# A qubit-circuit embedding recast as chain sums and pair factors on VectorE, with variances and score form beside it

**Profiler page.** One profiled execution on the slowest core, in us unless ns is written; L12 is line 12 of the kernel. 1 busy time (PEld: TensorE's weight loads), 2 busy tenths in 40 slices (PEclk: granted clock), 3 DMA queues, 4 the chain that ended last, 5 costly groups with the idle time before them and its releaser, 6 DMA issues. The chain is left out here.

```text
span 436.2 us, 5619 instructions
## 1 busy us (share of the span) xinstructions
PE 258.3 (59%) x1313; PEld 174.4 (40%) x1313; DVE 202.4 (46%) x708; ACT 92.4 (21%) x189; POOL 267.2 (61%) x304
## 2 busy tenths in 40 slices
PE   0859100037361633766777510689899988989870
PEld 0645000022130322444544310367667556767650
DVE  7310599932879893477564470132323213332210
ACT  0000200001421210344343120132322221222310
POOL 5787349620089004658777773067886748888865
PEclk9999655555556555799696555699999998999995
DMA  8447000000000023111111110035554325555520
GB/s 236 75 182 249 10 0 0 0 1 2 0 0 0 2 66 150 48 44 51 48 48 48 49 50 12 14 39 61 63 59 57 43 31 61 59 64 65 55 26 0
DMA packets 28425, 22.57 MB, mean 52 GB/s; under 512 B 15722, under 2 KB 25834, under 8 KB 28075
## 3 DMA queue, kind: packets, MB, share of 16 engines
q0 software_dynamic: 13440, 7.95, 16.3%
q1 hardware_dynamic: 14956, 14.28, 10.3%
HBM read 7.26 MB, written 15.73 MB: 53 GB/s over the span
## 5 line engine op out<-in xcount | busy, mean ns | idle before, releaser
L603 POOL DMA_INDIRECT out<-string_stages,xb x72 | 112.3, 1560 | 52.5 <-DVE string_stages L1012 23.5
L1379 PE MATMUL bank_b<-string_stages,hid 128*128 x432 | 79.1, 334 | 5.6 <-DVE string_stages L1012 4.8
L1012 DVE TENSOR_SCALAR string_stages<-bank_b,xb 128x192 f32<-128x192 f32 x72 | 30.1, 418 | 106.6 <-PE bank_b L1379 71.1
L1379 PEld LDWEIGHTS bank_b<-string_stages,hid 128*128 128x128 f32 x432 | 71.8, 193 | 16.6 <-issue 16.1
L575 POOL DMA_INDIRECT routed<-rows,slot x64 | 62.4, 976 | 18.8 <-issue 18.8
L1370 PE MATMUL bank_a<-xt,up_all 128*128 128x512 f32 x108 | 52.1, 620 | 9.5 <-ACT hid L1122 8.7
L127 POOL TENSOR_TENSOR x_str<-string_stages 128x32 f32<-128x32 f32 (+2 forms) x72 | 22.1, 346 | 38.0 <-DVE string_stages L751 38.0
L1122 ACT ACTIVATE hid<-bank_a 128x384 f32<-128x384 f32 x72 | 31.6, 492 | 56.0 <-PE bank_a L1370 55.3
L472 POOL DMA_INDIRECT theta_all<-angles,ids x32 | 30.7, 958 | 12.0 <-issue 9.1
L1250 PE MATMUL bank_b<-queries_t,keys_t 32*128 32x512 f32 x64 | 25.3, 872 | 14.6 <-ACT queries_t L1053 9.5
L1370 PEld LDWEIGHTS bank_a<-xt,up_all 128*128 128x128 f32 x108 | 19.7, 196 | 32.5 <-issue 20.6
(11 more groups left out here) (231 smaller groups left out, 363.7 us busy)
## 6 DMA issues: line engine op xcount, KB each, us to landing
routed<-pad_rows SPq DMA_DIRECT2D x8, 528.0 KB, 5.1
out<-hres SPq DMA_DIRECT2D x8, 384.0 KB, 2.3
string_stages<-down_w SPq DMA_DIRECT2D x1, 2304.0 KB, 8.2
up<-up_w SPq DMA_DIRECT2D x1, 1536.0 KB
xb<-routed SPq DMA_DIRECT2D x72, 16.0 KB, 1.7
out<-string_stages,xb POOLq DMA_INDIRECT x72, 3.5
routed<-rows,slot POOLq DMA_INDIRECT x64
up<-up_w SPq DMA_DIRECT2D x1, 780.0 KB
```

The source lines that it names most:

```text
L603: pool.indirect_dma_start(out=out_rows, out_offset=bass.IndirectOffsetOnAxis(xb[:, m // STEP % RING, m % STEP, DEST:DEST + 1].bitcast(I32) ...
L1012: dve.tensor_scalar(y[:, m % STEP, :], bank_b[:, m % 2, 0:D], xb[:, m // STEP % RING, m % STEP, SHARE:SHARE + 1], None, ALU.mult).then_inc ...
L1379: mm = pe.matmul(bank_b[:, m % 2, 0:D], hid[:, m % STEP, c, :], down[:, bass.ds(first + c * D, D)], start=(c == 0), stop=(c == HC - 1))
```

**Timings so far.**

| what | value |
|---|---|
| measured time, median of 3 runs | 437.13 us (435.65 to 437.14) |
| the profiled execution | 438.11 us, span 436.2 us |
| VectorE busy | 202.4 us (46%), 708 instructions |
| GpSimd busy | 267.2 us (61%), 304 instructions |
| TensorE busy | 258.3 us (59%), 1313 matmuls |
| ScalarE busy | 92.4 us (21%), 189 instructions |
| mean granted TensorE clock | 0.774 of full speed |

**Reference program.**

```python
params = quantum_params[token_ids.reshape(-1)]
ev = _circuit_expvals(params)                 # 6 values of a token
h = ev @ post_w.T + post_b                    # (8, 512, 192)
h = h + attention(layernorm(h), W_qkv, b_qkv)
h = h + experts(layernorm(h), Wg, W1, b1, W2, b2)   # top 2 of 8, GELU, softmax of the two scores
```

**Patch.** The strings and their tables go. The Z values come from a chain along the ring of qubits: a 4 x 4 table per step, multiplied by that step's matrix and summed. The X values come from factors that two neighbours share, and the last one from its own small tables. All of it runs on VectorE, in about 105 operations a chunk; GpSimd has none of it. The angles are reordered on the host, and the last layer's Z rotations, which no value needs, are left unread, 30 angles in place of 36. The angle reduction of the first chunk stands ahead of the weight folding, and the memset of the replicated features no longer waits for the fused up weights, since those buffers have their own room. All 32 gathers are issued in a row, ahead of the constants. The variance of the first norm and the score form are one product with replicated weights and one reduction on VectorE, where the variance had been a transpose and a matmul on TensorE. In the loop the parts of the second chunk stand behind the norm of a batch, and batch 4 enters behind the context of batch 2.

```diff
-            gather_angles(0, CT)
...
-            gather_angles(CT, T)
-            for part in (x_strings_low, x_strings_high, x_strings_last, x_weights, x_sums):
-                part(0)
+            gather_angles(0, T)
...
+            def reduce_angles(c):
+                n = COUNT[c]
+                theta = theta_all[:, TILE0[c]:TILE0[c] + n, 0:USED]
+                count, near, fold = [a[:, 0:n, 0:USED] for a in (turns, turned, folded)]
+                dve.wait_ge(angles_in[c], 16 * n)
...
+                dve.tensor_scalar(near, theta, PI_BELOW, -PI_BELOW, ALU.min, ALU.max).then_inc(reduced, 1)
+                dve.wait_ge(reduced, c + 1)
+                dve.scalar_tensor_tensor(fold, near, -1.0, near, ALU.mult, ALU.max).then_inc(folded_done, 1)
...
+            def chain_products(c, k):
+                n = COUNT[c]
+                f = of(chain, n)[:, k - 1].rearrange("p (a x z) t -> p a x z t", a=4, x=2)
+                m = of(step_m, n)[:, k - 1].rearrange("p (x y z) t -> p x y z t", x=2, y=2)
+                q = of(chain_q, n)
+                cstep(dve.tensor_tensor(q[:, :, 1], f[:, :, 1].unsqueeze(2).to_broadcast([P, 4, 2, 2, n]),
+                                        m[:, 1].unsqueeze(1).to_broadcast([P, 4, 2, 2, n]), ALU.mult))
+                for z in range(2):
+                    cstep(dve.tensor_tensor(q[:, :, 0, :, z], f[:, :, 0, 1 - z].unsqueeze(2).to_broadcast([P, 4, 2, n]),
+                                            m[:, 0, :, z].unsqueeze(1).to_broadcast([P, 4, 2, n]), ALU.mult))
+
+            def chain_sum(c, k):
+                n = COUNT[c]
+                q = of(chain_q, n).rearrange("p a x y z t -> p a x (y z) t")
+                cstep(dve.tensor_tensor(of(chain, n)[:, k].rearrange("p (a s) t -> p a s t", a=4), q[:, :, 0], q[:, :, 1],
+                                        ALU.add))
...
+            circuit_parts = (rotations, matrices, strings, pairs, sums, expectations)
...
+            dve.memset(pad_rows[:, :, DEST:DEST + 1].bitcast(I32), TOKENS).then_inc(pads_ready, 2)
+            reduce_angles(0)
+
             dve.wait_ge(lifted_done, 1)
             dve.tensor_copy(lqk0[:, :, :], bank_a[:, 0:2, 0:P])
...
+            step(dve.memset(u_rep[:, :, :, :, :], 0.0))
+            step(dve.memset(w_rep[:, :, :, :, :], 0.0))
             dve.wait_ge(gram_done, 1)
             quadrants(var2_w, bank_d, GATE + E, weights_done)
             dve.wait_ge(score_rep, 1)
-            dve.tensor_scalar(score_w[:, :, :], bank_b[:, 1, 0:E * E].rearrange("p (a b) -> p a b", a=E), SCALE, None,
-                              ALU.mult).then_inc(weights_done, 1)
-            dve.wait_ge(up_done, 1)
-            step(dve.memset(u_rep, 0.0))
-            step(dve.memset(w_rep, 0.0))
-            join()
...
             def variance1(c):
-                dve.wait_ge(t1_done, c + 1)
-                dve.tensor_tensor(var1_p[:, :, :], bank_c[:, 0:CT * E].rearrange("p (t f) -> p t f", f=E),
-                                  ev[:, c * CT:(c + 1) * CT, 0:E], ALU.mult).then_inc(t1_read, 1)
...
+                n = COUNT[c]
+                tiles = slice(TILE0[c], TILE0[c] + n)
+                dve.wait_ge(ev_done, c + 1)
+                step(dve.tensor_tensor(
+                    form_p[:, 0:n].rearrange("p t a b f -> p t (a b) f"),
+                    ev[:, tiles, 0:PU].unsqueeze(2).to_broadcast([P, n, 2 * E, PU]),
+                    form_w[:, :, :, 0:PU].rearrange("p a b f -> p (a b) f").unsqueeze(1).to_broadcast([P, n, 2 * E, PU]),
+                    ALU.mult))
+                join()
+                step(dve.tensor_reduce(form_s[:, 0:n].rearrange("p t a b -> p t (a b)"),
+                                       form_p[:, 0:n].rearrange("p t a b f -> p t (a b) f"), AX.X, ALU.add))
...
+                if i == -2:
+                    reduce_angles(1)
+                if i == -1:
+                    rotations(1)
+                    matrices(1)
+                if i == 0:
+                    strings(1)
+                    pairs(1)
+                if i == 1:
+                    sums(1)
+                    expectations(1)
+                    variance1(1)
+                if i == 2:
+                    features(1)
+                    spread_u(4)
                 if i + 2 < BATCHES:
                     row_max(i + 2, 0)
...
             trig(0)
+            trig(1)
             up_copy()
-            evt_copy(0)
             for i in range(-2, BATCHES + 2):
+                late = i in LATE
...
                 if 0 <= i < BATCHES:
                     context(i)
+                if late:
+                    factor(i + 2)
+                    keys(i + 2)
+                    both_scores(BATCHES, i + 2, 1)
```

More of the change, by code:

```diff
@@ L26 @@
 PI_BELOW = 3.1415925
[L29 to L57, removed]
@@ L60, in table_place @@
[L60 to L100, removed]
@@ L104 @@
[L104 to L127, removed]
+CHUNK_BATCHES = (4, 4)
@@ L149, in build @@
     RING = 4
[L150 to L153, removed]
+    CHUNKS = len(CHUNK_BATCHES)
+    LAST = [sum(CHUNK_BATCHES[:c + 1]) for c in range(CHUNKS)]
+    TILE0 = [(LAST[c] - CHUNK_BATCHES[c]) * TILES for c in range(CHUNKS)]
+    COUNT = [n * TILES for n in CHUNK_BATCHES]
+    CT = max(COUNT)
+    LATE = [LAST[c] - 2 for c in range(CHUNKS - 1)]
+    USED = ANGLES - QUBITS
     F = P // TILES
@@ L178, in build, with table @@
         turns, turned, folded = [angle_stages[:, i] for i in range(3)]
-        sine = sb("sine", [P, ANGLES, CT])
-        cosine = sb("cosine", [P, ANGLES, CT])
+        sine = sb("sine", [P, 2, USED, CT])
+        cosine = sb("cosine", [P, 2, USED, CT])
         half_pi = sb("half_pi", [P, 1])
[L182 to L195, removed]
+        def table(name, *dims):
+            return sb(name, [P, int(np.prod(dims)) * CT]), dims
+        bloch = table("bloch", QUBITS, 8)
+        turn = table("turn", QUBITS, 3)
+        turn_s = table("turn_s", QUBITS)
+        step_m = table("step_m", QUBITS - 2, 8)
+        chain = table("chain", QUBITS, 16)
+        chain_q = table("chain_q", 4, 2, 2, 2)
+        ends = table("ends", 6)
+        tails = table("tails", 6)
+        parity = table("parity", QUBITS - 1, 2)
+        pair_b = table("pair_b", QUBITS - 2, 2, 3)
+        pair_e = table("pair_e", QUBITS - 1, 9)
+        pair_s = table("pair_s", QUBITS - 1, 2)
+        pair_d = table("pair_d", QUBITS - 1, 3)
+        first_h = table("first_h", 4)
+        first_w = table("first_w", 2)
+        last_r = table("last_r", 9)
+        last_t = table("last_t", 8)
+        last_v = table("last_v", 2)
+        last_2 = table("last_2", 6)
+        last_a = table("last_a", 3, 4)
+        last_c = table("last_c", 2, 8)
+        z_exp = table("z_exp", QUBITS)
+        z_tmp = table("z_tmp", 2, QUBITS - 1)
+        x_exp = table("x_exp", QUBITS)
         ev = sb("ev", [P, T, F])
@@ L476, in _ @@
             pool.wait_ge(ids_in, 16)
-            gather_angles(0, CT)
[L478 to L481, removed]
-            step(pool.memset(ones_b[:, :], 1.0))
-            step(pool.memset(both[:, 0, TILES, :], 0.0))
-            step(pool.iota(blk_i[:, :], [[1, BLOCKS]], base=0, channel_multiplier=0))
-            step(pool.iota(exp_i[:, :], [[1, E]], base=0, channel_multiplier=0))
@@ L486, in _ @@
-            join()
-            pool.memset(pad_rows[:, :, DEST:DEST + 1].bitcast(I32), TOKENS).then_inc(pads_ready, 2)
-            step(pool.memset(rows[:, :, :, :, UNIT:UNIT + 1], 1.0))
-            for k in range(2):
-                step(pool.iota(rows[:, :, k, :, DEST].bitcast(I32), [[SEQ, BATCHES], [1, TILES]], base=0,
-                               channel_multiplier=TILES))
-            step(pool.affine_select(out=before_f[:, :], in_=ones[:, :], compare_op=ALU.is_gt, fill=0.0, base=0,
-                                    pattern=[[1, P]], channel_multiplier=-1))
@@ L577, in scatter, with constants @@
                             in_=rows[:, b, k, j, :], in_offset=None).then_inc(scattered, 16)
+            def constants():
+                step(pool.iota(blk_i[:, :], [[1, BLOCKS]], base=0, channel_multiplier=0))
+                step(pool.iota(exp_i[:, :], [[1, E]], base=0, channel_multiplier=0))
+                pool.wait_ge(ones_done, 1)
+                step(pool.affine_select(out=before_f[:, :], in_=ones[:, :], compare_op=ALU.is_gt, fill=0.0, base=0,
+                                        pattern=[[1, P]], channel_multiplier=-1))
+                pool.wait_ge(rows_clear, 1)
+                step(pool.memset(rows[:, :, :, :, UNIT:UNIT + 1], 1.0))
+                for k in range(2):
+                    step(pool.iota(rows[:, :, k, :, DEST].bitcast(I32), [[SEQ, BATCHES], [1, TILES]], base=0,
+                                   channel_multiplier=TILES))
+                join()
+                step(pool.tensor_copy(blk[:, :], blk_i[:, :]))
+                step(pool.tensor_copy(exp_f[:, :], exp_i[:, :]))
```

(176 more changed lines are left out.)

444 lines of the change are left out of this document (181 added, 263 removed).

**Predicted.** VectorE was taken to bound the first hundred microseconds, everything after hanging on the expectation values. First keys 29 us sooner plus 12 in the loop made 41, less about 3: 38 gained, so 399 us, between 387 and 410.

**Effect.** Change in run time: -10.0%.

The kernel after took 393.6 us, median of 9 runs (390.84 to 397.66), against 436.27 us for the kernel before, taken beside it: a ratio of 0.9005, 95% interval 0.898 to 0.9029. That is 42.7 us less.

A forecast was written before the change was run, and what follows sets the result against it.

The forecast's parts named there:

- The start: Before the first chunk's circuit: earlier angle reduction and no wait for up weights start it near 38 us instead of 55, 17 us gained.
- The circuit: First chunk on VectorE: about 105 operations, nearly all small, take 22 us instead of 32, 10 us gained.
- The variance and score form: Before first keys: two wide products and reductions added, a transpose, a Gram matrix and later products saved; about 2 us gained.
- The loop: Second chunk's reduction and sines lose 5 us; its shorter circuit and earlier variance return about 5, 5, 1 and 6; 12 net.
- What was taken off: From the summed gain: about 3 us less for DMA traffic on the early gathers and for batches at a lower clock.
- The other side: Strongest way to end slower: 105 dependent operations at 0.6 us each, both chunks exposed, 440 us; chance of slower 0.02.

**Why the prediction was right, and where its sizes were off.**

**The outcome and its main cause.** The prediction was 399 us, 387 to 410, from a gain of 38; measured were 393.6 us and a gain of 42.7. The main cause is the one it named: everything hangs on the first chunk's expectation values, and these stand at 57.02 us in place of 86.77, 29.8 us sooner, 17.5 by an earlier start and 12.3 by a shorter circuit. That such a lead goes through to the end was shown by putting the wait for the up weights back: the circuit began 13.5 us later and the kernel took 405.77 us, 12.2 more.

**The start: said 17 us, measured 17.5.** The prediction had the angle reduction over near 29 us, the weight chain some 11 us later and the circuit at 38. They came at 30.3, 12.3 us later and 37.8. Alone, in the old kernel, this order gave less than that, 10.4 us (425.97 beside 436.39; 13.0 between the profiled executions): the old circuit then ran more slowly, its 78 string products taking 17.23 us in place of 13.70.

**The circuit: said 22 us long and 10 gained, measured 19.2 and 12.3. This is the term that was mis-sized.** The step was to take nearly all of the 105 new operations as small, to price each at the 0.18 us that an old string product took, and to add something for a few wide ones. The 105 came to 0.19 us each on the mean, near that price, but by luck: from start to start the 42 of up to 32 numbers a partition took 0.10 us, and 51, far more than a few, had over 64 numbers and took 0.27. Nor was 0.18 us the old product's own price. With GpSimd's X strings left out of the old kernel the same 78 products took 8.04 us, 0.10 each, and the 46 of the second chunk 4.78 us in place of 10.35. The old circuit was on two engines, and the second one took away from the first: GpSimd's half had been hidden behind VectorE's, ready 2 us ahead of it, and yet cost 11.2 us of VectorE's time; without it the old kernel took 423.0 us beside 435.91. Conversely, thirteen idle additions on GpSimd beside the new circuit stretched that from 19.2 to 27.6 us and the kernel to 399.89 us. What GpSimd does beside VectorE stands in no step of the prediction.

The Trainium skill states this in "SBUF — State Buffer", section "Who interferes with whom": GpSimd's read port is also VectorE's second one, and a VectorE instruction with two inputs in SBUF contends with a GpSimd instruction that reads SBUF, one waiting for the other's end. The traces agree: all string products have two inputs there, and five VectorE operations went through beside a product and an addition of GpSimd in 2 us, against 33 in 3.2 us beside an idle GpSimd.

That the X values moved to VectorE is not a gain by itself, as far as the rows tell. The old circuit took 31.5 us, 25.2 with GpSimd's X strings left out, and the new one takes 19.2, X values included: 6.3 of the 12.3 us came from the quiet GpSimd, 6.0 from the new sums. The new X values take some 10 of the 19.2 us (60 of the 105 operations, counted by the tables that they write), more than the 6.3 that a quiet GpSimd gave back; what pays is that the Z chain, with what both share, takes 9.5. No run moved the X strings alone.

**The variance and score form: said 2 gained, measured 0.8.** From the values to the first spread features it was 10.84 us and is 10.09; the two wide operations take 2.02 us each.

**The loop: said 12 net, measured 14.** The second chunk's reduction and sines ahead of the first keys cost 3.9 us (said 5). The four turns behind gave 9.1, 6.7, -1.0 and 3.2 (said 5, 5, 1, 6). Their sum, 18, is near the 17 that was said, but the single turns are not well told apart: with the parts moved behind the row maximum, as they stood before, the first turns came later and the kernel took 392.07 us, no different. What the loop gains from is a shorter second chunk (its circuit took VectorE 31 us in three turns and now takes 19, by the rows): leaving that chunk's circuit out of the new kernel altogether gave 379.27 us, so 14 of the 25 us that its parts take in the trace (22.7 on VectorE, 2.2 on ScalarE) still lie on the path.

**What was taken off: said 3, measured 3.** From 44.6 us at the third batch's norm the lead falls to 41.7 at the end. In the old kernel GpSimd's scatters paced the batches from there on at 11.17 us; in the new one the third batch takes 13.21, with GpSimd waiting 2.06 us for VectorE. The granted clock was 0.50 and 0.78 (1.00 is 2.4 GHz, 0.50 is 1.2) in two batches where the old kernel had 0.78 and 1.00: the clock rose one batch later in the new kernel. The two batches, first in the old kernel and then in the new one (busy time and count of PE, PEld, DVE, ACT and POOL, then granted clock, DMA share and GB/s):

```profile
174.50:188.80 14.30, 10.32 (x80) 6.26 (x80) 7.83 (x44) 5.99 (x13) 6.75 (x8) 0.78 0.12 38
188.80:199.90 11.10, 7.58 (x79) 4.86 (x83) 7.99 (x45) 5.02 (x11) 8.77 (x9) 1.00 0.14 47
```

```profile
129.40:144.20 14.80, 12.38 (x68) 7.05 (x60) 5.64 (x24) 4.19 (x12) 6.33 (x8) 0.50 0.11 35
144.20:157.40 13.20, 9.70 (x75) 5.80 (x75) 7.50 (x40) 5.50 (x12) 8.80 (x10) 0.78 0.13 42
```

This is read from the two traces; no run varied it, so that the lower clock made the batch longer is not shown. Of the other reason that the prediction gave for these 3 us, DMA traffic on the early gathers, the start shows nothing: it came 17.5 us sooner where 17 was said.

**What adds up and what is left open.** Alone in the old kernel, the order of the start gave 10.4 us and GpSimd's half taken out 12.9. The 12.9 is not all GpSimd's: in the profiled execution of that kernel the circuit also began 3.8 us sooner, for the up matmuls were done sooner. The remaining 19 or so are put down to the new sums themselves, the narrower work on VectorE in both chunks and the earlier variance of the second; this is worked out as a difference (42.7 - 10.4 - 12.9), and none of them was run alone, so it may hold some of what the first two give together.

**The other side.** Slower was to be had if the 105 operations cost 0.6 us each; the small ones were issued some 0.1 us apart.

**What to carry to other kernels.**

A duration read beside a busy neighbour is not the instruction's own: before a row is used as a price, see what GpSimd did meanwhile, and look for the same instruction beside an idle one. Work put on GpSimd to spare VectorE can take back part of what it spares, here 11.2 us of VectorE's time, when both read two operands from SBUF; that the half is "hidden" says only when it ends. And where a serial chain heads the kernel, look first at what stands ahead of it in the queue of its engine for no need of its own: the wait for the up weights, which the circuit never read, was worth 12 us.

**What was not expected.**

- The 78 string products took 8.04, 13.70 and 17.23 us in three kernels, on the same shapes: 8.04 with GpSimd idle, the other two beside its X strings. Why the same X strings stretched them more with the early start was not settled; GpSimd's own 36 string products then took 9.85 us in place of 11.78.
- TensorE's up matmuls changed length in mid-row with the granted clock at 1.00 all along: 1.49 us a pair at first, then 0.81 (1.28 and 0.65 from one pair's start to the next). In the profiled run of the old kernel the change came at about 40 us, in that of the old kernel without X strings at about 33 us, and the circuit began 3.8 us sooner there. Why the change comes when it does was not settled; in the new kernel nothing on VectorE waits for these matmuls any more.
